# Expert layer of a twelve-layer Perceiver kernel: the choice of experts for both batches in shared operations, an earlier square root, and more filler products

## What was changed

`top_weights` goes. Its work is done for both batches by the same instructions on tiles of 128 x 2 x 32; only the search of the eight largest and the running count stay one for each batch. The scaling by 1/(QUP * ASC) moves into the reciprocal (two elements) and into the constant for the shared experts. The largest values and the two comparisons stand ahead of `activate(0)`; `w_low(3)` and `activate(1)` come ahead of the rest of the choice; `activate(2)` and `w_low(4)` behind it. On ACT the square root moves from behind the parts of experts 0 and 1 to behind `w_high(0)`. The filler products at the start are 22 in place of 13.

```diff
@@ -1598,27 +1598,6 @@
 RING = 4
 
 
-def top_weights(nc, dve, chain, choice, value, e, top, best, tmp, one, small, eps, out, b):
-
-    c, v = choice[:, b, :], value[:, b, :]
-    gt, eq, cum = tmp[:, 0, 0:e], tmp[:, 1, 0:e], tmp[:, 2, 0:e]
-    chain(nc.vector.max(best, c))
-    kth = best[:, top - 1:top]
-    chain(nc.vector.tensor_scalar(gt, c, kth, None, ALU.is_gt))
-    chain(nc.vector.tensor_scalar(eq, c, kth, None, ALU.is_equal))
-    chain(nc.vector.tensor_tensor_scan(cum, one[:, 0:e], eq, 0.0, ALU.mult, ALU.add))
-    chain(nc.vector.tensor_reduce(small[:, 0:1], gt, AX_X, ALU.add))
-
-    chain(nc.vector.tensor_scalar(small[:, 0:1], small[:, 0:1], -1.0, float(top), ALU.mult, ALU.add))
-    chain(nc.vector.scalar_tensor_tensor(eq, cum, small[:, 0:1], eq, ALU.is_le, ALU.mult))
-    chain(nc.vector.tensor_tensor(gt, gt, eq, ALU.add))
-    chain(nc.vector.tensor_tensor(gt, gt, v, ALU.mult))
-    chain(nc.vector.tensor_reduce(small[:, 1:2], gt, AX_X, ALU.add))
-    chain(nc.vector.tensor_scalar(small[:, 1:2], small[:, 1:2], eps, None, ALU.add))
-    chain(nc.vector.reciprocal(small[:, 1:2], small[:, 1:2]))
-    chain(nc.vector.tensor_scalar(out, gt, small[:, 1:2], None, ALU.mult))
-
-
 def moe_layer(k, name, slot, loaded, stage_loads):
     nc, g, ps, n = k.nc, k.g, k.ps, k.ln
     router, norm_w = pieces(k, slot, (DC * ME, D))
@@ -1639,9 +1618,12 @@
         ms = sb("ms", [P, B])
         sc = sb("sc", [P, B, ME])
         mx = sb("mx", [P, B])
-        best = sb("best", [P, 8])
-        tmp = sb("tmp", [P, 3, ME])
-        small = sb("small", [P, 2])
+        best = sb("best", [P, B, 8])
+        gt = sb("gt", [P, B, ME])
+        eq = sb("eq", [P, B, ME])
+        cum = sb("cum", [P, B, ME])
+        need = sb("need", [P, B])
+        total = sb("total", [P, B])
         wt = sb("wt", [P, B, MALL])
         silu = sb("silu", [P, 3, T])
         av = sb("av", [P, 3, T])
@@ -1672,7 +1654,7 @@
 
             @block.tensor
             def _(pe):
-                keep_busy(k, 7, 13)
+                keep_busy(k, 7, 22)
                 wait_weights(k, pe, slot, loaded)
                 pe.wait_ge(s.h_ready, 1)
                 for c in range(DC):
@@ -1750,13 +1732,13 @@
                     nc.scalar.copy(ap[:, e % 3, 0, :], av[:, e % 3, :]).then_inc(s.a_high, 1)
 
                 ln_scalar(k, act, n)
-                for e in range(2):
+                w_high(0)
+                act.wait_ge(s.ms_ready, 1)
+                nc.scalar.activation(ms[:], ms[:], ACT.Sqrt, bias=k.zero[:]).then_inc(s.rms_ready, 1)
+                w2_scale(0)
+                for e in range(1, 3):
                     w_high(e)
                     w2_scale(e)
-                act.wait_ge(s.ms_ready, 1)
-                nc.scalar.activation(ms[:], ms[:], ACT.Sqrt, bias=k.zero[:]).then_inc(s.rms_ready, 1)
-                w_high(2)
-                w2_scale(2)
                 act.wait_ge(s.hT_psum, 1)
                 nc.scalar.copy(flat(hT[:]), ps[:, 0, :]).then_inc(s.hT_ready, 1)
                 nc.scalar.copy(flat(hTp[:, 0, :, :]), ps[:, 0, :]).then_inc(s.hT_high, 1)
@@ -1846,19 +1828,41 @@
                 for b in range(B):
                     last = nc.vector.tensor_scalar(sc[:, b, :], sc[:, b, :], mx[:, b:b + 1], None, ALU.mult)
                 chain(last)
+                full = [P, B, ME]
+
+                def wide(v):
+
+                    return v.rearrange("p (b a) -> p b a", a=1).broadcast_to(full)
+
+                for b in range(B):
+                    last = nc.vector.max(best[:, b, :], sc[:, b, :])
+                chain(last)
+                kth = best[:, :, MTOP - 1:MTOP].broadcast_to(full)
+                nc.vector.tensor_tensor(gt[:], sc[:], kth, ALU.is_gt)
+                chain(nc.vector.tensor_tensor(eq[:], sc[:], kth, ALU.is_equal))
                 activate(0)
-                chain(nc.vector.memset(wt[:, :, ME:], 1.0))
-                for b in range(B):
-                    top_weights(nc, dve, chain, sc, sc, ME, MTOP, best[:], tmp, k.ones, small, 0.0,
-                                wt[:, b, 0:ME], b)
-                    activate(b + 1)
-                chain(nc.vector.tensor_scalar(wt[:], wt[:], 1.0 / (QUP * ASC), None, ALU.mult))
+                w_low(3)
+                activate(1)
+                nc.vector.memset(wt[:, :, ME:], 1.0 / (QUP * ASC))
+                for b in range(B):
+                    nc.vector.tensor_tensor_scan(cum[:, b, :], k.ones[:, 0:ME], eq[:, b, :], 0.0, ALU.mult, ALU.add)
+                chain(nc.vector.tensor_reduce(need[:], gt[:], AX_X, ALU.add))
+                chain(nc.vector.tensor_scalar(need[:], need[:], -1.0, float(MTOP), ALU.mult, ALU.add))
+                chain(nc.vector.tensor_tensor(cum[:], cum[:], wide(need[:]), ALU.is_le))
+                chain(nc.vector.tensor_tensor(eq[:], eq[:], cum[:], ALU.mult))
+                chain(nc.vector.tensor_tensor(gt[:], gt[:], eq[:], ALU.add))
+                chain(nc.vector.tensor_tensor(gt[:], gt[:], sc[:], ALU.mult))
+                chain(nc.vector.tensor_reduce(total[:], gt[:], AX_X, ALU.add))
+                chain(nc.vector.reciprocal(total[:], total[:]))
+                chain(nc.vector.tensor_scalar(total[:], total[:], 1.0 / (QUP * ASC), None, ALU.mult))
+                chain(nc.vector.tensor_tensor(wt[:, :, 0:ME], gt[:], wide(total[:]), ALU.mult))
+                activate(2)
+                w_low(4)
                 dve.wait_ge(s.x_started, 1)
-                w_low(3)
                 for e in range(MALL):
                     if e >= 3:
                         activate(e)
-                    if 1 <= e < MALL - 3:
+                    if 2 <= e < MALL - 3:
                         w_low(e + 3)
                     if e:
                         add(e - 1)
```

## The computation

```python
E, K, I = 32, 4, 128
h = rmsnorm(x, norm_w); flat = h.reshape(-1, 256)
scores = softmax(flat @ router_w.T)                # 32 experts
topk_w, topk_ids = top_k(scores, K)                # 4 of them
topk_w = topk_w / sum(topk_w)
act_e = silu(flat @ w1[e][:, :I]) * (flat @ w1[e][:, I:])
routed = sum over chosen e of topk_w[e] * (act_e @ w2[e])
shared = silu(flat @ sg) * (flat @ su) @ sd
out = x + routed + shared
```

## Baseline

| | |
|---|---|
| median of 3 runs | 1501.81 us (1501.22 to 1506.0) |
| the profiled execution's own time | 1499.64 us |
| its span | 1497.8 us, 25556 instructions |
| PE busy | 1246.4 us (83%) |
| DVE busy | 1161.9 us (78%) |
| ACT busy | 855.1 us (57%) |
| POOL busy | 304.5 us (20%) |
| expert layer in the span | about 1041.8 to 1133.6 us |

### Its profile

The page is one execution under the profiler, slowest core; times in us unless marked ns, Lnnn a source line. Parts: engine busy times, 40 slices in busy tenths (PEclk is TensorE's granted clock), DMA queues, the critical chain, the costliest instruction groups (busy, mean ns, idle before and its releaser), DMA issues. The chain is left out here.

```text
span 1497.8 us, 25556 instructions
## 1 busy us (share of the span) xinstructions
PE 1246.4 (83%) x9828; PEld 852.9 (57%) x9832; DVE 1161.9 (78%) x2288; ACT 855.1 (57%) x1107; POOL 304.5 (20%) x235
## 2 busy tenths in 40 slices
PE   3899998556888889769889999857797899998787
PEld 1577776342334555548456776635684666766454
DVE  5788886587888999748489989765896899897563
ACT  3777675612666878542266676523693666665423
POOL 0000000100240110000005525500361065155010
PEclk9999999877999999979999999988799999999979
DMA  5799988101008999990299998921463898979500
GB/s 236 127 178 185 191 160 159 54 32 68 1 0 146 189 196 198 174 199 13 101 158 186 193 190 150 164 89 43 129 189 119 164 172 169 180 139 174 106 0 8
DMA packets 561641, 199.58 MB, mean 133 GB/s; under 512 B 547200, under 2 KB 547584, under 8 KB 560256
## 3 DMA queue, kind: packets, MB, share of 16 engines
q1 hardware_dynamic: 561536, 198.18, 65.7%
HBM read 60.51 MB, written 0.26 MB: 41 GB/s over the span
## 5 line engine op out<-in xcount | busy, mean ns | idle before, releaser
L596 DVE SCALAR_TENSOR_TENSOR arena<-L_xattn_sm,L_xattn_rr,arena 128x1024 f16<-128x1024 f32 x192 | 274.5, 1470 | 11.0 <-ACT arena L495 10.9
L570 DVE CUSTOM_DVE_ANT_0 L_xattn_sm<-ps,L_xattn_bias 128x1024 f32<-128x1024 f32 x192 | 231.0, 1221 | 63.2 <-issue 60.3
L399 PE MATMUL ps<-ctxT,L_xattn_qk 128*128 128x512 f16 x1152 | 271.3, 386 | 6.7 <-DVE L_xattn_qk L557 6.3
L495 ACT ACTIVATE arena<-L_xattn_sm,L_xattn_rr 128x1024 f16<-128x1024 f32 x192 | 210.0, 1141 | 111.7 <-DVE L_xattn_rr L587 110.8
L485 ACT ACTIVATE L_xattn_sm<-L_xattn_sm,L_xattn_nm 128x2048 f32<-128x2048 f32 x96 | 192.2, 2002 | 77.3 <-DVE L_xattn_nm L579 76.4
L411 PE MATMUL ps<-arena,ctx 128*128 128x128 f16 x3072 | 197.0, 225 | 27.1 <-DMA arena<-arena 26.9
L411 PEld LDWEIGHTS ps<-arena,ctx 128*128 128x128 f16 x3072 | 184.9, 101 | 42.6 <-DMA arena<-arena 30.8
L399 PEld LDWEIGHTS ps<-ctxT,L_xattn_qk 128*128 128x128 f16 x1152 | 113.0, 100 | 138.8 <-issue 12.6
L421 PEld LDWEIGHTS ps<-arena,ctx 128*128 128x128 f16 x1536 | 93.5, 98 | 22.3 <-DMA arena<-arena 5.0
L421 PE MATMUL ps<-arena,ctx 128*128 128x128 f16 x1536 | 101.5, 219 | 3.4 <-DMA arena<-arena 3.4
L2087 PE MATMUL ps<-arena 128*128 128x512 f16 x384 | 91.6, 390 | 0.0
(11 more groups left out here) (528 smaller groups left out, 2085.5 us busy)
## 6 DMA issues: line engine op xcount, KB each, us to landing
arena<-in_L_xattn_w SPq DMA_DIRECT2D x48, 320.0 KB, 4.2
L_ffn_ring<-in_L_ffn_experts SPq DMA_DIRECT2D x34, 384.0 KB, 3.6
arena<-in_L_ffn_experts SPq DMA_DIRECT2D x8, 768.0 KB, 8.6
arena<-arena SPq DMA_TRANSPOSE x199, 4.5
arena<-in_L_ffn_codes SPq DMA_DIRECT2D x1, 3072.0 KB, 11.3
arena<-in_L_ffn_scales SPq DMA_DIRECT2D x8, 384.0 KB, 23.4
arena<-in_L_attn_w SPq DMA_DIRECT2D x1, 2163.0 KB, 11.1
arena<-in_ctxT SPq DMA_DIRECT2D x1, 2048.0 KB, 7.7
```

Source lines behind the costliest of these rows:

```text
L399: last = nc.tensor.matmul(ps[:, at, :], qk[:, h // 2, qp, h % 2, b * P:(b + 1) * P], k.ctxT[:, cp, b, at * 512:(at + 1) * 512], start=(a = ...
L495: nc.scalar.mul(pp[:, u % 2, 0, at], sm[:, u % 2, at], rr[:, u % 2:u % 2 + 1]).then_inc(s.p_high, 1)
L570: nc.vector.tensor_tensor_reduce(sm[:, u % 2, half * 1024:(half + 1) * 1024], ps[:, 2 * half:2 * half + 2, :].rearrange("p a n -> p (a n)" ...
L596: nc.vector.scalar_tensor_tensor(pp[:, u % 2, 1, at], sm[:, u % 2, at], rr[:, u % 2:u % 2 + 1], pp[:, u % 2, 0, at], ALU.mult, ALU.subtrac ...
```

## Forecast, written ahead of the run

Gains lie ahead of the PE-bound steady loop, where PE waits 4.74 us for h and 6.11 for DVE's choice of experts. up(4) 7.7 us earlier, 0.2 lost: -7.5 us, from 1501.81 to 1494.3; range 1491.0 to 1498.3.

## Measured

| | before | after |
|---|---|---|
| median, us (15 runs each, one chip) | 1503.17 (1499.43 to 1510.43) | 1498.93 (1494.45 to 1503.59) |
| second comparison (17 and 12 runs) | 1505.24 (1496.9 to 1512.93) | 1498.13 (1494.3 to 1501.14) |
| the profiled execution's own time, us | 1499.64 | 1498.93 |
| span, us | 1497.8 | 1497.2 |
| expert layer, three profiles, us | 92.31, 91.13, 91.70 | 84.40, 84.74, 85.27 |

What follows compares the result with a forecast made beforehand.

Steps and rivals of the forecast that it cites:

- The root: ACT, layer start: square root starts near 1046.25 instead of 1047.89; h 1.65 us earlier, copy of hT 1.7 (1.2 if held).
- The fillers: PE, layer start: 22 products take 5.0 us, end 1.05 us ahead of the transposes; no cost, clock costed at nothing.
- Choice, part one: DVE ahead of `activate(0)`: two searches and two comparisons, about 0.8 us, fit into its 0.99 us idle time.
- `activate(1)`: DVE: comes at 1056.5 instead of 1060.85, second silu 1.82 us behind the first; `w_low(3)` fits into the gap.
- Choice, part two: DVE, `activate(1)` to `activate(2)`: 4.15 us, including two scans 1.2 and ten chained instructions 2.5, plus 0.3 for POOL's hold.
- Rival B: Merged chain on DVE: POOL holds it each time, 4 x 0.67 = 2.7 us instead of 0.3; 1496.7 us; chance 0.05.
- The restart: PE from up(4): starts 7.7 us earlier, after about 2.5 us idle; 0.2 us added up to up(7).
- The sum: Whole program: -7.7 + 0.2 = -7.5 us, median 1494.3 us; chance 0.70.
- The next layers move along: Layers behind the expert layer: they shift with its gain of 7.5 us, which the total keeps.
- C: Weights' transfers bound the layer, gain at the head is waited for in the ring: 1500 to 1502 us; chance 0.05.
- D: Loop behind up(4): short waits keep PE at 1.2 GHz, 1.85 us more per expert; ten give about 1513; chance 0.05.
- The bounds: Mechanism's gain: -8.4 us (no hold by POOL, no loss at the restart) to -5.

Runs made afterwards that it cites:

- the first pair: First profile of the kernel before and first of the changed kernel, both unchanged: expert layer 92.31 and 84.40 us.

## Looking back

### Why the prediction was right or wrong, by its steps

1. **The root** was right: it starts 4.48 us into the layer, 4.40 forecast. h gained only 1.27 in place of 1.65, as it took 1.29 beside POOL's operation of 1046.48, not 1.00. The copy of hT gained 1.72 nevertheless, since the transposes took 0.63 in place of 1.08.
2. **The fillers: a step that failed.** "I cost the clock at nothing there; the cover is the choice on DVE." It is no cover: the rest of the choice now stands behind `activate(1)`, and that waits for the second silu, which waits for PE. In the run with 13 fillers `activate(1)` came 1.15 to 1.5 us later and up(4) 0.7 to 1.0. The prediction named 0.23 us between the silus; that run had 0.84. The forecast did not suffer, because with the 22 fillers the second silu came 1.72 us behind the first, 1.82 forecast. The size of the loss rests on one run.
3. **Choice, part one** was right: `activate(0)` idles 0.21 us, 0.19 forecast (0.99 less 0.8).
4. **`activate(1)`** was right: 14.39 to 14.72 us into the layer against 14.65.
5. **Choice, part two** came to 4.18 us, 4.45 forecast, by luck: two errors cancelled. The scan of 0.58 at 1061.96 was read as an unheld scan; it was a held one. Undisturbed it takes 0.2, so two scans were priced 1 us too high, and the hold too low: 0.3 where 0.40 + 0.38 + 0.43 = 1.2 us were lost (0.60, 0.55, 0.65 against 0.20, 0.17, 0.22). The row taken as evidence against the rule of the Trainium skill ("SBUF — State Buffer", section "Who interferes with whom") was evidence for it. By that rule a DVE instruction with two inputs in SBUF, or in a two-port mode, and a GpSimd instruction that reads SBUF exclude each other; the trace agrees, three held instructions for three POOL operations, each held 0.12 to 0.14 us less than POOL's operation still had to run (1056.61 - 1056.09 = 0.52 against 0.40 for the scan). In which mode the scaling of `need`, with one input, ran, no row shows. Rival B had the mechanism, and its sign, single operations over 0.5 us, did appear; but it had four holds of 0.67, 2.7 in all, and measured were three of 0.4. Merging did not bring these holds. Two more rows of the kernel before were long beside POOL, the comparison at 1057.39 and the first batch's scan; DVE first, then POOL:

```profile
1058.14 0.64 DVE L1609 TENSOR_TENSOR_SCAN L_ffn_tmp<-ones,L_ffn_tmp 128x32 f32<-128x32 f32 x1
```

```profile
1057.40 0.67 POOL L1785 TENSOR_TENSOR L_ffn_ap<-L_ffn_av,L_ffn_ap 128x256 f16<-128x256 f32 x1 [7.45 <-ACT L_ffn_ap L1750]
1058.03 0.67 POOL L1778 TENSOR_TENSOR L_ffn_parts<-L_ffn_w2s,L_ffn_parts 128x256 f16<-128x256 f32 x1
```

   With 0.24 for the comparison (its twin of the second batch) and 0.2 for a scan the three lost 0.48 + 0.44 + 0.38 = 1.3 us before, about as much as the three do now.
6. **The restart** was right in the first pair: PE waited 2.09 us (2.5 forecast), then 0.67 for down(3), and up(4) to up(7) took 0.31 us longer than before (0.2 forecast). That was luck too. The 6.43 us of before held products at a low clock; in the two other profiles of that kernel the stretch took 5.9, while in those of the changed one it took 6.73 and 7.56. In the means the restart costs 0.9 us, so this term was sized too small.
7. **The sum.** up(4) starts 7.9 us earlier in the layer in the means (7.7 forecast), the restart takes 0.9 back, and behind up(7) nothing changes: -6.9, and -7.9 in the first pair, against -7.5. "The next layers move along" is the other step that failed: in the means about 2.2 us are given back in one of them, with the reserve made above on what causes it. The rivals C and D did not come: the loop is as before, with no wait for transfers. The bounds hold two small slips: without hold and restart loss the sum is -8.5, not -8.4, and 8.4 below the profiled execution is 1491.2, not 1491.0.

### What to carry to other kernels

Before a duration is taken as a price, look at what POOL did beside that very row; an undisturbed row of the same kind is the price. Merging and reordering were worth little or half apart (order 0, merging 3.0, together 5.7 us): the order alone put one expert's products ahead of PE's wait, but the wait then ended 1.4 us later. A gain in one layer can go with a loss in a later one, where the clock falls on other products, so profile several executions and add up layers, not only the total.

### What the hardware showed unexpectedly

A DVE scan of 128x32, 0.20 us alone, took 0.58 to 0.64 beside a POOL operation of 0.67; a scaling of two elements per partition went from 0.17 to 0.55, a comparison of 128x64 from 0.22 to 0.65 or 0.72. The same layer of the same program ran 46.84 to 49.11 us without any change to it or its inputs, and where it was longest its projections met PE's 1.2 GHz.
